# Rows of 20 expert pairs scattered to DRAM instead of summed by one-hot products

## The diff under test

The first 20 pairs no longer use one-hot products. A table of destinations (token and rank among the token's experts, found by a running count over the selection) is stored beside the gates in DRAM and gathered with each row. ScalarE writes the gated rows of a pair to one of eight slots, and GpSimd scatters them by an indirect DMA to a DRAM buffer with six rows per token, one row for each rank; unused slots go to a dump area. The buffer is zeroed early. After the last scatter it is read back (eight transfers of 768 KB), VectorE adds the six rows of each token, and one matmul by the identity for each token tile adds them into the PSUM sums. The other 12 pairs keep the one-hot products. Weights get 21 places in place of 8, most in memory that earlier stages leave free; the loops are unrolled.

```diff
+NA = 20
+HOMES = 21
+SLOTS = 8
+AHEAD = 11
 LN_EPS, RMS_EPS, SCALE = 1e-5, 1.1920929e-07, 2.5
 BIG = 1e30
-ROW = D + E
+ROW = D + 2 * E
...
+    c[:, C_DST:C_DST + NT] = TOPK * (p[:, None] + P * np.arange(NT)[None, :]) - 1 - TOPK * np.arange(NT)[None, :]
+    c[:, C_DUMP:C_DUMP + NA] = TOPK * T + p[:, None] + P * np.arange(NA)[None, :]
...
+    acc_dram = nc.dram_tensor("acc_rows", [TOPK * T + NA * P, D], F32, kind="Internal").ap()
     x_v = x.rearrange("b (i p) d -> p (b i) d", p=P)
     out_v = out.rearrange("b (i p) d -> p (b i) d", p=P)
     xf_v = xf_dram.rearrange("(i p) d -> p i d", p=P)
+    acc_v = acc_dram[0:TOPK * T, :].rearrange("(i p r) d -> i p (r d)", p=P, r=TOPK)
+    zero_v = acc_dram[0:TOPK * T, :].rearrange("(p a b) d -> p a (b d)", p=P, b=4)
...
+        xg = sz_flat[:, 0:SLOTS * ROW].rearrange("p (s d) -> p s d", s=SLOTS)
...
+        y_rows = sp_flat.rearrange("p (s d) -> p s d", s=SLOTS)
...
+        homes = [ring[:, s, :, :].rearrange("p b n -> p (b n)") for s in range(RING)]
+        for whole, count in ((w_flat, 3), (hot_flat, HOTS), (low_flat, 2), (high_flat, 2), (xlow_flat, 2)):
+            homes += [whole[:, 4 * D * n:4 * D * (n + 1)] for n in range(count)]
+        weights = [homes[j % HOMES].rearrange("p (b n) -> p b n", b=2) for j in range(PAIRS)]
...
+            sp.wait_ge(zeros_ready, 1)
+            sp.dma_start(zero_v, y_zero.unsqueeze(1).to_broadcast([P, 2 * TOPK, 4 * D])).then_inc(acc_zeroed, 16)
             sp.wait_ge(proj_done, 2 * NPROJ)
-            for s in range(RING):
-                load_slot(sp, s, s)
+            for j in range(RING + 3):
+                load_pair(sp, j)
+            sp.wait_ge(mix_done, NT)
+            for j in range(RING + 3, HOMES):
+                load_pair(sp, j)
...
+            sp.wait_ge(rank_ready, 1)
+            sp.dma_start(xf_v[:, :, D:ROW], extra).then_inc(xf_stored, 16)
...
+            for j in range(HOMES, PAIRS):
+                sp.wait_ge(down_done, j - HOMES + 1)
+                load_pair(sp, j)
+            for q in range(SLOTS):
+                sp.wait_ge(scattered[q], 16 * len(range(q, NA, SLOTS)))
+            sp.wait_ge(hs_read, 1)
+            sp.wait_ge(down_done, HOMES)
+            for i in range(NT):
+                sp.dma_start(back[i], acc_v[i]).then_inc(back_loaded[i], 16)
...
+            g.memset(y_zero, 0.0).then_inc(zeros_ready, 1)
...
+            pool.wait_ge(acc_zeroed, 16)
...
+            def gather(j):
+                if j >= SLOTS:
+                    pool.wait_ge(gT_done, j - SLOTS + 1)
+                    pool.wait_ge(gate_ready, j - SLOTS + 1)
+                    pool.wait_ge(dest_ready, min(j - SLOTS + 1, NA))
+                pool.indirect_dma_start(out=xg[:, j % SLOTS, :], out_offset=None, in_=xf_dram,
                                         in_offset=bass.IndirectOffsetOnAxis(ap=tok_u[:, j:j + 1], axis=0))\
-                    .then_inc(gathered[j % RING], 16)
+                    .then_inc(gathered[j % SLOTS], 16)
+            def scatter(j):
+                pool.wait_ge(dest_ready, j + 1)
+                pool.wait_ge(y_ready, j + 1)
+                pool.indirect_dma_start(out=acc_dram,
+                                        out_offset=bass.IndirectOffsetOnAxis(ap=dest_u[:, j:j + 1], axis=0),
+                                        in_=y_rows[:, j % SLOTS, :], in_offset=None)\
+                    .then_inc(scattered[j % SLOTS], 16)
+            for j in range(AHEAD):
+                gather(j)
+            for j in range(NA):
+                scatter(j)
+                if j + AHEAD < PAIRS:
+                    gather(j + AHEAD)
+            for j in range(NA + AHEAD, PAIRS):
+                gather(j)
...
+            def y_out(j):
                 act.wait_ge(down_done, j + 1)
                 act.wait_ge(gate_ready, j + 1)
-                if not (type(j) is int and j < 2):
-                    act.wait_ge(added, j - 1)
-                a.activation(y_parts[:, q % 2, 0, :], bank[1][:, 0:D], ACT.Copy, scale=gate_s[:, q:q + 1])\
+                if j >= SLOTS:
+                    act.wait_ge(scattered[j % SLOTS], 16 * (j // SLOTS))
+                a.activation(y_rows[:, j % SLOTS, :], bank[1][:, 0:D], ACT.Copy, scale=gate_s[:, j:j + 1])\
+                    .then_inc(y_ready, 1)
...
+            act.wait_ge(acc_zeroed, 16)
+            for n in range(PAIRS + 3):
+                if n < PAIRS:
+                    slots_out(n)
+                if 2 <= n < PAIRS + 2:
+                    hidden_out(n - 2)
+                if n >= 3:
+                    (y_out if n - 3 < NA else y_high)(n - 3)
...
+            ranks = work[:, 0:E * NT]
+            link(v.tensor_tensor_scan(ranks, ones_b[:, 0:1].to_broadcast([P, E * NT]),
+                                      sel_b[:].rearrange("p i e -> p (i e)"), 0.0, ALU.mult, ALU.add))
+            v.tensor_tensor(dest, ranks.rearrange("p (i e) -> p i e", e=E),
+                            cst[:, C_DST:C_DST + NT].unsqueeze(2).to_broadcast([P, NT, E]), ALU.add)\
+                .then_inc(rank_ready, 1)
...
+            v.tensor_scalar(empty, tokf, float(T), float(16 * T), ALU.is_ge, ALU.mult).then_inc(empty_ready, 1)
...
+            def slot_column(col, pairs_out, accum):
+                return v.scalar_tensor_tensor(out=pairs_out, in0=col, scalar=1.0, in1=cst[:, C_SIDE:C_SIDE + 2],
+                                              op0=ALU.mult, op1=ALU.mult, accum_out=accum)
+            def gate_of(j):
+                dve.wait_ge(gathered[j % SLOTS], 16 * (j // SLOTS + 1))
+                slot_column(xg[:, j % SLOTS, D + 2 * j:D + 2 * j + 2], gate2[:, j, :], gate_s[:, j:j + 1])\
+                    .then_inc(gate_ready, 1)
+            def dest_of(j):
+                link(slot_column(xg[:, j % SLOTS, D + E + 2 * j:D + E + 2 * j + 2], dest2[:, j, :], dest_s[:, j:j + 1]))
+                v.tensor_scalar(dest_u[:, j:j + 1], dest_s[:, j:j + 1], empty[:, j:j + 1],
+                                cst[:, C_DUMP + j:C_DUMP + j + 1], ALU.add, ALU.min).then_inc(dest_ready, 1)
+            def hot_of(j):
+                if j < NA + HOTS:
+                    dve.wait_ge(down_done, RING + 3 + HOTS)
+                else:
+                    dve.wait_ge(added, j - NA - HOTS + 1)
+                v.tensor_scalar(hot[:, j % HOTS, :], token_no, tokf[:, j:j + 1], None, ALU.is_equal)\
+                    .then_inc(hot_ready, 1)
+            def sum_back(i):
+                dve.wait_ge(back_loaded[i], 16)
+                b = back[i]
+                link(v.tensor_tensor(b[:, 0:3 * D], b[:, 0:3 * D], b[:, 3 * D:6 * D], ALU.add))
+                link(v.tensor_tensor(b[:, 0:D], b[:, 0:D], b[:, D:2 * D], ALU.add))
+                v.tensor_tensor(b[:, 0:D], b[:, 0:D], b[:, 2 * D:3 * D], ALU.add).then_inc(back_summed, 1)
 
             dve.wait_ge(token_no_ready, 1)
-            expert_steps(0)
-            with dve.Fori(1, PAIRS // RING) as it:
-                expert_steps(it)
-            for n in range(PAIRS - 3, PAIRS):
-                y_low(n % RING, n)
+            for n in range(PAIRS + 3):
+                if n >= NA + 3:
+                    y_low(n - 3)
+                if n < PAIRS:
+                    gate_of(n)
+                    if n < NA:
+                        dest_of(n)
+                    else:
+                        hot_of(n)
+                    dve.wait_ge(relu_ready, n + 1)
+                    v.tensor_tensor(hx[:, n % 2, :], hr[:, n % 2, :], bank[2][:, 0:EI], ALU.mult).then_inc(hid_ready, 1)
+                if n >= PAIRS - 4:
+                    sum_back(n - PAIRS + 4)
+            sum_back(NT - 1)
...
+                if 1 <= j <= NA:
+                    pe.wait_ge(y_ready, j)
+                elif j > NA:
+                    pe.wait_ge(y_low_ready, j - NA)
...
+                    pe.wait_ge(back_summed, i + 1)
+                    t.matmul(total[i], ident, back[i][:, 0:D], start=False, stop=False)
...
+            for n in range(PAIRS + 2):
+                if n + 1 < PAIRS:
+                    transpose_slots(n + 1)
+                if n < PAIRS:
+                    up(n)
+                if n < 4:
+                    i, m = NT - 2 + n // 2, SC // 2 * (n % 2)
+                    shared_down(i, i + 1, range(m, m + SC // 2))
+                if 1 <= n <= PAIRS:
+                    turn(n - 1)
+                if n >= 2:
+                    down(n - 2)
+                if NA <= n - 3 < PAIRS - 2:
+                    add(n - 3)
```

More of the change, by code:

```diff
@@ L66 @@
 C_SIDE = C_PAR + 2
-NCONST = C_SIDE + 2
+C_DST = C_SIDE + 2
+C_DUMP = C_DST + NT
+NCONST = C_DUMP + NA
 def constants():
@@ L115, in program @@
         xT_sb = sb("xT_sb", [P, KD, T])
+        with nc.sbuf_tensor("xT_late", [P, KD, T], F32) as xT_late:
+            pass
         xT_low = sb("xT_low", [P, KD, T], F32R)
@@ L126, in program @@
         da_sb = sb("da_sb", [P, R, T])
+        with nc.sbuf_tensor("w_late", [P, KD, NPROJ * P], F32) as w_late:
+            pass
```

(182 more changed lines are left out.)

40 lines of the change are left out of this document (6 added, 34 removed).

## The program it belongs to

```python
idx, wts = _router(x, gate_w, e_bias)            # 6 experts of 64 per token, and their weights
shared = _relu2(x @ shared_up_w.T) @ shared_down_w.T
...
keep = pos < CAP                                 # CAP = 64 tokens per expert
xd = jnp.zeros((E, CAP + 1, D), x.dtype).at[e_flat, slot].set(x[tok])
h = _relu2(jnp.einsum('ecd,eid->eci', xd, w1))   # D = 256, 128 hidden
yd = jnp.einsum('eci,edi->ecd', h, w2)
y_assign = yd[e_flat, slot] * gate
routed = jnp.zeros((T, D), x.dtype).at[tok].add(y_assign)
return (shared + routed).reshape(orig)           # then a layer norm and the residual
```

## Where the time went without the edit

| what | value |
|---|---|
| measured time, median of 3 | 284.77 us |
| the profiled execution's span | 284.3 us |
| TensorE matmul busy | 246.4 us (87%) |
| VectorE, ScalarE, GpSimd busy | 180.0, 116.4, 89.9 us |
| DMA, mean over the span | 105 GB/s |
| one-hot products, line 1262 | 480 matmuls, 65.1 us |
| indirect gathers, line 429 | 32, 36.4 us of GpSimd |

### Its profile

One profiled execution on the slowest core, in us unless ns is written; L12 is line 12 of the kernel. 1 busy time (PEld: TensorE's weight loads), 2 busy tenths in 40 slices (PEclk: granted clock), 3 DMA queues, 4 the chain that ended last, 5 costly groups with the idle time before them and its releaser, 6 DMA issues.

```text
span 284.3 us, 4478 instructions
## 1 busy us (share of the span) xinstructions
PE 246.4 (87%) x1525; PEld 182.6 (64%) x1526; DVE 180.0 (63%) x482; ACT 116.4 (41%) x267; POOL 89.9 (32%) x80
## 2 busy tenths in 40 slices
PE   8289989986979767959889999999999999999850
PEld 3268856865577645424666777787777777777650
DVE  3699998798789986895933544444334444444284
ACT  3347678664325545514203333222333333323343
POOL 1589500592343340010057533333223330000013
PEclk9759999996999995968999999999999999999995
DMA  7950000019400022001024866566665664200004
GB/s 210 367 166 0 2 1 1 0 9 387 197 0 0 3 74 74 0 0 40 0 53 127 267 198 185 181 196 190 176 172 176 188 189 148 76 0 2 1 4 144
DMA packets 14641, 29.88 MB, mean 105 GB/s; under 512 B 2976, under 2 KB 8992, under 8 KB 14624
## 3 DMA queue, kind: packets, MB, share of 16 engines
q1 hardware_dynamic: 13088, 24.42, 26.1%
q0 software_dynamic: 1536, 5.24, 6.9%
HBM read 27.30 MB, written 2.36 MB: 104 GB/s over the span
## 4 chain that ended last, share of the span: by engine, by line
PE 58%; DVE 29%; ACT 5%; issue 4%; DMA 2%; SPq 1%; POOL 0%; DVEq 0%; ACTq 0%
PE bank L1262 22%; PE bank L1234 7%; PE bank L1252 7%; DVE cv_sb L754 4%; PE bank L1125 4%; PE bank L1114 3%; DVE st L674 3%; PE bank L1244 3%; PE bank L1223 3%; DVE sp_sb L774 2%; DVE nmr L690 1%; PE bank L1073 1%; DMA w_full<-in_w_in 1%; PE bank L1061 1%; DVE cv_sb L815 1%
## 5 line engine op out<-in xcount | busy, mean ns | idle before, releaser
L1262 PEld LDWEIGHTS bank<-y_parts,hot 128*128 128x128 f32 x480 | 58.9, 188 | 11.5 <-issue 11.2
L1262 PE MATMUL bank<-y_parts,hot 128*128 128x256 f32 x480 | 65.1, 288 | 0.0
L429 POOL DMA_INDIRECT sz_sb<-xf_rows,tok_u x32 | 36.4, 1138 | 69.0 <-DVE gate L991 48.5
L996 DVE TENSOR_SCALAR hot<-c_sb 128x1024 fp32r<-128x1024 f32 x32 | 24.2, 755 | 30.8 <-PE bank L1262 30.8
L642 ACT ACTIVATE sz_sb<-bank 128x128 f32<-128x128 f32 x32 | 8.9, 278 | 71.3 <-PE bank L1234 71.3
L981 DVE SCALAR_TENSOR_TENSOR y_parts<-bank,gate_s,y_parts 128x256 fp32r<-128x256 f32 x32 | 15.5, 484 | 29.0 <-ACT y_parts L630 29.0
L1061 PE MATMUL bank<-xT_high,w_high 128*128 128x512 f32 x56 | 23.7, 422 | 1.6 <-DVE xT_low L739 1.6
L1063 PE MATMUL bank<-xT_high,w_low 128*128 128x512 f32 x56 | 23.1, 413 | 0.0
L1062 PE MATMUL bank<-xT_low,w_high 128*128 128x512 f32 x56 | 23.0, 410 | 0.0
L754 DVE SCALAR_TENSOR_TENSOR cv_sb<-xi_sb,ch_sb,cv_sb 128x512 f32<-128x512 f32 x21 | 22.1, 1051 | 0.7
L1234 PE MATMUL bank<-ring,sz_sb 128*64 128x128 f32 x256 | 21.0, 285 | 0.0
(11 more groups left out here) (161 smaller groups left out, 452.4 us busy)
## 6 DMA issues: line engine op xcount, KB each, us to landing
ring<-in_w_exp SPq DMA_DIRECT2D x32, 512.0 KB, 3.7
w_full<-in_w_in SPq DMA_DIRECT2D x7, 256.0 KB, 5.4
x_sb<-in_x SPq DMA_DIRECT2D x4, 256.0 KB, 3.9
xf_rows<-xn_sb SPq DMA_DIRECT2D x2, 512.0 KB, 2.9
out_x<-x_sb SPq DMA_DIRECT2D x4, 256.0 KB, 2.2
wh_sb<-in_w_h2i SPq DMA_DIRECT2D x1, 512.0 KB, 6.8
wo_sb<-in_w_out SPq DMA_DIRECT2D x1, 512.0 KB, 7.6
su_sb<-in_w_su SPq DMA_DIRECT2D x1, 512.0 KB, 7.3
```

What stands on the lines that cost most here:

```text
L429: pool.indirect_dma_start(out=xg[:, j % RING, :], out_offset=None, in_=xf_dram, in_offset=bass.IndirectOffsetOnAxis(ap=tok_u[:, j:j + 1], ...
L996: v.tensor_scalar(hot[:, q % HOTS, :], token_no, tokf[:, bass.ds(it * RING + q, 1)], None, ALU.is_equal).then_inc(hot_ready, 1)
L1262: ins = t.matmul(total[i], hot[:, q % HOTS, P * i:P * (i + 1)], y_parts[:, q % 2, part, :], start=False, stop=False)
```

## A guess before measuring

TensorE was taken as the limit between 145 and 270 us. Saving 33 us on twenty pairs and adding 5 us for end and ranking scan turned 284.8 into about 257 us, 249 to 269 us in 8 of 10 cases.

## Measured

Change in run time: -10.4%.

The changed kernel takes 255.02 us (median of 4 runs, 254.05 to 256.5) against 284.49 us before in the same series: a ratio of 0.896, 95% interval 0.891 to 0.901, so 29.5 us less. The profiled execution spans 252.2 us, before 284.3 us; it was the fastest of the four, so the traces differ by more, 32.1 us.

The account below looks back on a forecast made before the run.

Parts of the forecast that it names:

- sixteen products a pair: TensorE's one-hot products, 2.17 us of each 3.74 us pair; taking them from 20 of 32 pairs saves 33 us.
- The step: One scattered expert pair on TensorE: 1.8 us of remaining products plus handovers, put at 2.1 us instead of 3.74 us.
- handovers: Within a pair's step, passing to ScalarE (0.38 us for transposed rows alone) and VectorE, which the removed products used to hide.
- GpSimd's lag would not bind: Gather plus scatter take 2.5 us a pair against TensorE's 2.1; a lead of about 16 us covers 8 us of lag.
- The sum: Whole kernel: 284.8 us before, minus 33 us saved, plus 5 us added, giving about 257 us.
- The end: After the last pair: two of eight VectorE sums and eight float32 products join the path, counted as 4 us.
- the 0.48 us for 256 columns: VectorE's time read from the profile, used to estimate three additions of a sum at the end as 1.7 us.
- The ranking scan: Ahead of the token lists, finding each token's ranks adds perhaps 1 us.
- The way to the other side: Scatters costing some 3 us use up the gathers' lead and delay the read-back; about 290 us; slower by over 1%: 0.04.

## Review

### Why the prediction was right

**The main cause of the gain is that TensorE, the limit, is rid of sixteen products a pair.** The prediction said so, and it held. A step of one expert pair went from 3.74 to 1.80 us for twenty pairs, 20 x 1.94 = 39 us. With products of zeros put back in these steps alone, and all else of the change kept, the step was 3.76 us and the kernel took 289.2 us, 1.5% more than the kernel before. So the earlier weight loads, the 21 places and the unrolled loops give nothing by themselves; what they are worth once the products are gone was not tested.

**The step was put at 2.1 us, with 0.3 us for handovers that the products used to hide; it is 1.80 us.** That was too cautious: the transposes, both expert products and the turn of the hidden values stand end to end on TensorE, and ScalarE and VectorE finish inside them. This term is 6 us better than forecast.

**The claim that GpSimd's lag would not bind failed.** The prediction let gathers run some 16 us ahead and lose 0.4 us a pair. The price of a transfer was right: a scatter takes 0.99 us and 0.30 between, like a gather, so 2.57 us a pair. But with the faster step the lead shrinks by 0.77 us a pair, not 0.4, and it was not 16 us but 10.8 us at pair 11, of which a landing needs 3. It was used up at pair 22. TensorE waited 3.1 us for gathers in the profiled run. With the scatters issued by SyncE as plain stores of the same bytes, every one of these waits was gone, at the same DMA load (400 GB/s), and the kernel took 249.6 us, 5.4 us less. With the scatters left out it took 248.3 us. The weights that move at the same time matter only for the first 0.6 us of the waits: with those loads left out, the one profiled run kept 2.4 us.

**The sum came out close partly by luck, because errors cancel.** The step came out 6 us better than forecast, and late gathers and a stretch of low clock took 5 of them back. From the first transposes of the expert stage to the last sums it was 122.0 us before and 88.2 us after, 33.9 us less where 33 were forecast: 39 us from the steps, less 3.5 us that the twenty steps lose by late gathers, less 1.6 us in a stretch of low clock from 148 to 152 us (granted 0.59). The second loss was not foreseen; it is a matter of the run, for the runs without scatters and without read-back had the clock at 1.00 in that stretch with the same program up to there.

In the traces the expert stage also starts 1.6 us earlier than before, and the end is 2.2 and 1.2 us longer (below): 33.9 + 1.6 - 2.2 - 1.2 = 32.1 us. Low clock also followed the waits for late gathers in two runs (0.51 with the second weight loads left out, 0.62 with the read-back left out), but not in the changed kernel's own trace. With the scatters replaced by plain stores the kernel gained more than the 3.5 us of late gathers. Between the two profiled runs 5.0 us lie in the expert stage (the 3.5, and the 1.6 of low clock) and 1.2 us behind the last addition, less 1.4 us by which the stage starts later: 4.8 us, where the medians differ by 5.4.

**The end was put at 4 us and costs 3.4 us, of which 1.2 were not foreseen.** Two additions of six rows run on VectorE after the last pair, at 1.8 us each; the prediction said 1.7, though the 0.48 us for 256 columns that it names would alone give 2.4. They hold the layer norm back: its first statistics start 3.4 us after the first of the last sums, before 1.2 us. The eight products with the identity hide behind VectorE: from these statistics to the last addition it is 10.5 us, before and after. With read-back, additions and these products left out, the stretch from the last sums to the last addition is 11.7 us as before the change, against 13.9 us with them, so they cost 2.2 us. The other 1.2 us lie between the last addition and the end of the span: 3.9 to 4.0 us in the four profiled runs with indirect scatters, 2.7 to 2.8 us in the three without. It goes with the scatters, and the traces do not show why. The 6.3 MB of read-back themselves cost nothing that shows: while they run, from 210 to 230 us, the steps stay at 3.75 us until the last pairs.

**The ranking scan was put at 1 us, and that is about right, though the start of the gathers hides it.** The first gather is issued at 142.9 us, before at 144.6 us; in the five other runs with the scan it lies between 142.6 and 145.3 us. But in these five runs VectorE goes on to the token lists 1.1 us after the product of TensorE that they need, because the scan and its addition still run; before, it goes on at once, and in the changed kernel's trace after 0.3 us, because there that product was itself late, in a stretch at a granted clock of 0.66.

**The way to the other side, a scatter of 3 us on GpSimd, did not happen.** Nothing came near it: the scatters took 1.05 us in the mean.

### What to carry to other kernels

Taking work off the limiting engine pays at the step's own rate only until the next engine's pitch is reached: compare the new step (1.80 us) with the issue pitch of whatever replaces the work (2.57 us for two indirect transfers), and ask how long the prefetch lead lasts, as lead less landing divided by the shortfall per step (here (10.8 - 3) / 0.77, ten pairs). What needs no indices belongs on another queue than GpSimd's. The Trainium skill (DMA: Bandwidth & Descriptors, section SWDGE vs HWDGE vs iDMA) gives plain transfers to SyncE or ScalarE and irregular ones to GpSimd; the run with plain stores agrees, with 5.4 us less. That run only prices the issue: both transfers of this kernel need indices, and with plain stores the first 20 pairs are missing from the output.

### What was not expected of the hardware

- An indirect transfer can take GpSimd longer while VectorE builds a one-hot matrix. The builds started at 187.90, 189.69 and 191.91 us and took 0.75 us each; the transfers issued at 188.10, 189.81 and 191.59 us took 1.41, 1.48 and 1.18 us instead of 0.97 to 0.99. That is 1.1 us more in all, just when the lead was used up. It does not always happen: the transfers issued at 203.89 and 207.74 us took 0.97 and 0.99 us beside builds that started at 203.90 and 207.65 us. The Trainium skill (DMA: Bandwidth & Descriptors, section SWDGE vs HWDGE vs iDMA) says that GpSimd writes its descriptors to memory from which some VectorE modes lock it out; the longer rows fit that, the last two show no such delay, and no run took the builds away.
- The DMA engines carried 405 GB/s at full load from 170 to 180 us, beside indirect transfers of rows of 1 to 1.5 KB; gathers issued then landed after 4.9 to 7.1 us (median 6.3), those issued before 158 us after 3.0 to 4.6 us (median 3.2).
- A chain of waits can name a transfer for far longer than anything stood still. In the changed kernel's chain these are the pieces around pair 18:

```profile
175.71 0.29 ACT dt_sb L730
176.02 0.29 DVE dt_sb L1118
176.55 6.04 DMA sz_sb<-xf_rows,tok_u
182.63 0.44 PE bank L1338 x2
```

The 6.04 us are the landing of one gather, while TensorE worked on three other pairs; its idle time before the transposes at 182.63 us was 0.24 us. The timeline of the engine has to be read beside the chain.
